# Transposes of attention probabilities in pairs of groups instead of one at a time

**Profile.** The page is one execution under the profiler, slowest core; times in us unless marked ns, Lnnn a source line. Parts: engine busy times, 40 slices in busy tenths (PEclk is TensorE's granted clock), DMA queues, the critical chain, the costliest instruction groups (busy, mean ns, idle before and its releaser), DMA issues.

```text
span 284.7 us, 5455 instructions
## 1 busy us (share of the span) xinstructions
PE 275.2 (97%) x2012; PEld 267.2 (94%) x2012; DVE 208.2 (73%) x701; ACT 177.8 (62%) x330; POOL 71.0 (25%) x69
## 2 busy tenths in 40 slices
PE   7999999989999999999999999999999999999895
PEld 6899999979999999999999999999999999998894
DVE  3887999988975599797675499797576586445753
ACT  1688898991675986540484986560393987422652
POOL 1030680296120193000110095000202077002010
DMA  6999524000700236000420155100240130000001
GB/s 184 356 287 373 197 66 167 2 1 2 229 2 34 70 123 230 3 2 0 157 77 2 53 168 172 61 2 1 96 137 2 37 112 2 0 3 0 0 12 64
DMA packets 22738, 24.81 MB, mean 87 GB/s; under 512 B 4020, under 2 KB 18872, under 8 KB 22712
## 3 DMA queue, kind: packets, MB, share of 16 engines
q1 hardware_dynamic: 21624, 24.20, 26.1%
q10 hardware_dynamic: 1088, 0.27, 0.4%
HBM read 22.37 MB, written 2.10 MB: 86 GB/s over the span
## 4 chain that ended last, share of the span: by engine, by line
PE 67%; DVE 12%; ACT 11%; DMA 5%; issue 3%; SPq 0%; DVEq 0%; ACTq 0%
PE acc L710 20%; PE s_ps L519 18%; PE e_ps L519 13%; PE e_ps L514 8%; PE acc L743 6%; DMA xl<-in_x_dram 3%; ACT e_ps L926 3%; ACT pt_hi L931 3%; DMA wT<-in_L_xattn_Wk_dram 2%; DVE pt_lo L1061 2%; ACT cT_hi L858 1%; DVE cT_lo L1092 1%; DVE pt_lo L1289 1%; ACT under L879 1%; DVE w1T L1101 1%
## 5 line engine op out<-in xcount | busy, mean ns | idle before, releaser
L710 PE MATMUL acc<-pt_hi,c_hi 128*128 128x256 f32 (+1 forms) x208 | 61.1, 294 | 0.0
L710 PE MATMUL acc<-pt_hi,c_lo 128*128 128x256 f32 (+1 forms) x208 | 58.8, 282 | 0.0
L710 PE MATMUL acc<-pt_lo,c_hi 128*128 128x256 f32 (+1 forms) x208 | 58.7, 282 | 0.0
L519 PE MATMUL s_ps<-cT_hi,qT_hi 128*128 128x400 f32 (+1 forms) x128 | 47.4, 371 | 1.4 <-DVE qT_lo L1056 1.1
L1061 DVE TENSOR_TENSOR pt_lo<-e_ps,pt_hi 128x512 fp32r<-128x512 f32 (+1 forms) x64 | 36.8, 586 | 13.6 <-ACT pt_hi L829 13.0
L457 POOL TENSOR_TENSOR c_lo<-c_raw,c_hi 128x1024 fp32r<-128x1024 f32 (+1 forms) x16 | 31.3, 1986 | 57.6 <-ACT c_hi L851 43.4
L519 PE MATMUL s_ps<-cT_hi,qT_lo 128*128 128x400 f32 (+1 forms) x128 | 44.2, 345 | 0.0
L519 PE MATMUL s_ps<-cT_lo,qT_hi 128*128 128x400 f32 (+1 forms) x128 | 44.2, 345 | 0.0
L829 ACT ACTIVATE pt_hi<-e_ps 128x512 fp32r<-128x512 f32 (+1 forms) x64 | 31.4, 508 | 20.2 <-PE e_ps L514 20.2
L1126 DVE CUSTOM_DVE_ANT_0 probs<-s_ps,mbias 128x402 f32<-128x402 f32 (+1 forms) x64 | 36.5, 570 | 6.2 <-issue 6.2
L496 POOL TENSOR_TENSOR xr<-xr,tb 128x256 f32<-128x256 f32 x16 | 11.9, 765 | 115.6 <-DVE xn L1183 115.6
(11 more groups left out here) (143 smaller groups left out, 588.5 us busy)
## 6 DMA issues: line engine op xcount, KB each, us to landing
cT_raw<-in_ctx_turned_dram SPq DMA_DIRECT2D x12, 512.0 KB, 5.2
c_raw<-in_ctx_dram SPq DMA_DIRECT2D x4, 1536.0 KB
xr<-in_x_dram SPq DMA_DIRECT2D x4, 512.0 KB, 4.3
out_dram<-xr SPq DMA_DIRECT2D x7, 256.0 KB, 2.1
mask_i<-in_mask_SxS_ik_dram SPq DMA_DIRECT2D x4, 400.2 KB, 8.5
xl<-in_x_dram SPq DMA_DIRECT2D x3, 512.0 KB, 4.1
w1raw<-in_L_ffn_W_dram SPq DMA_DIRECT2D x1, 1024.0 KB, 10.3
w2raw<-in_L_ffn_W_dram SPq DMA_DIRECT2D x1, 1024.0 KB, 12.4
```

The costliest lines, as they stand in the source:

```text
L519: ins = nc.tensor.matmul(ps, l, r, start=start and i == 0, stop=stop and i == len(parts) - 1)
L710: ins = nc.tensor.matmul(acc[h][:, d * D:(d + 1) * D], l, r, start=k == 0 and d == 0 and i == 0, stop=k == KT - 1 and d == DC - 1 and i == ...
```

**Old kernel.**

- time of the profiled execution: 286.47 us
- its span: 284.7 us
- TensorE matmul busy: 275.2 us (97%)
- VectorE busy: 208.2 us (73%)
- ScalarE busy: 177.8 us (62%)
- GpSimd busy: 71.0 us (25%)
- mean granted TensorE clock: 1.000
- transposes of `probs`, 208 matmuls: 32.0 us busy, 272 ns mean
- `pt_hi` of the groups, ScalarE, 64: 31.4 us busy, 508 ns mean
- `pt_lo` of the groups, VectorE, 64: 36.8 us busy, 586 ns mean
- masking of the scores, VectorE, 64: 36.5 us busy, 570 ns mean

**Reference program.**

```python
q = Q @ Wq + bq                      # Q is the layer norm of x, (4, 512, 256)
k = K @ Wk + bk                      # K = V = ctx, (4, 1601, 256)
v = V @ Wv + bv
scores = jnp.einsum('bqd,bkd->bqk', q, k) * scale
scores = jnp.where(mask == 0, -1e9, scores)
probs = jax.nn.softmax(scores, axis=-1)
attn = jnp.einsum('bqk,bkd->bqd', probs, v)
x = x + jnp.tanh(g_xattn[0]) * (attn @ Wo + bo)
...
x = x + jnp.tanh(g_ffn[0]) * ffn(layernorm(x))   # 256 -> 1024, gelu, -> 256
```

**Patch.** The groups T0 to T7 stand two at a time in front of scores 8, 10, 12 and 14; before, each stood alone in front of one of scores 8 to 15. In the product behind the scores, the other eight groups stand at four places instead of six. Every engine takes its order from these tables, so the evictions move too. No instruction is added or removed.

```diff
-SCORE = {n: [f"T{n - AHEAD}"] for n in range(AHEAD, NS)}
-KEY = [{0: ["T8"], 1: ["T11", "T10"], 2: ["T9"], 3: ["T12"], 5: ["T13", "T15"], 8: ["T14"],
+SCORE = {n: [f"T{n - AHEAD}", f"T{n - AHEAD + 1}"] if n % 2 == 0 else []
+         for n in range(AHEAD, NS)}
+KEY = [{0: ["T8", "T9"], 1: ["T11", "T10"], 3: ["T12", "T13"], 6: ["T14", "T15"],
         9: ["X0", "X1", "K0"], 11: ["K1"], 12: ["Q0"]},
        {1: ["K2"], 2: ["Q1", "K3"], 4: ["O0"], 5: ["N0"], 6: ["N1"], 9: ["N2"]}]
```

**Forecast.** The prediction took TensorE, busy 97% of the span, to bound the kernel; -0.6 us from fewer groups and +0.4 us from waits on masking, stated as near -0.3 us, gave 286.2 us, range 285.1 to 287.3.

**Outcome.** The edit hardly moved the run time (+0.47%).

The changed kernel takes 287.61 us (median of 20 runs, 287.13 to 289.18) against 286.53 us of the kernel before (20 runs); the ratio is 1.0047, 95% interval 1.0036 to 1.0059. It is slower by about half a percent and lies above the range that was forecast: the medians are 1.08 us apart, and the ratio stands for 1.35 us.

The account below looks back on a forecast made before the run.

Parts of the forecast that it names:

- Removing groups of transposes saves fixed cost, 24 times 0.025 us, -0.6 us: TensorE, scores and product behind them: 24 groups vanish, about 0.05 us fixed cost each, half counted, -0.6 us.
- The masking of score 8 comes behind two remainders, and score 10 waits 0.1 to 0.2 us in each of three batches, +0.4 us: VectorE, scores: masking ends at about 99.7 instead of 99.1, delaying the score that reuses its bank, +0.4 us.
- In the first batch about as much is lost as won: First batch's scores: about 0.5 us lost at score 10, about as much won from TensorE's present waits on masking.
- The product behind the scores in the first batch: Product stage of the first batch: the prediction gave it no cost of its own.
- The exponentials end before the product stage asks for them: Product behind the scores: exponentials still end before transposes T12 and T14 need them; no cost was counted.

**Why the prediction was wrong.**

The main cause: putting the transposes of two groups together at every second score also put their two remainders together on VectorE, ahead of the masking that frees a score's PSUM bank. There are two such banks, so score 10 needs the masking of score 8, and in each of batches 2 to 4 it now waits 0.30 us on TensorE. With only the groups at the scores paired the kernel took 287.51 us, and batches 2 to 4 took 186.60 us of it; with the same pairs and VectorE's order alone put back it took 286.23 us, and those batches 185.77. The kernel before took 286.28 us beside it, and 185.82 us for those batches. This makes 0.80 us of the loss; the rest lies in the first batch and is shown only in part.

- **"Removing groups of transposes saves fixed cost, 24 times 0.025 us, -0.6 us": this term was wrong, nearly nothing was saved.** The forecast took 0.05 us per group from a group of a single tile and charged half of it to every group. Two groups of four and two score products take 3.08 us before (95.87 to 98.95) and joined (96.10 to 99.18) alike: the first product after transposes takes 0.27 us to the next instead of 0.18, and a join removes one of these, but eight tiles take 0.79 us to their product where two times four take 0.70 or 0.71. Only joining a one-tile group to a full one saves, 0.07 us at the first place (98.95 to 101.75 is 2.80; joined, without a wait, 98.61 to 101.34 is 2.73) and 0.05 at the second (2.77 before, 2.72 in the changed kernel); the score stage as a whole became 0.05 to 0.07 us shorter, the wait taken out. In the product behind the scores, where only full groups were joined, the changed batches 2 to 4 took 0.02 to 0.05 us more up to the next stage's first matmul. With the pairs put on TensorE alone, batches 2 to 4 took 185.82 us, as before; in two of these batches a wait of 0.15 us for a masking stood where the first one-tile join would have saved. The Trainium skill, "TensorE: Matmul & The Clock Gate", section "Part 4: PE-mode transpose", gives about 275 ns for a transpose in one kernel's context; the rows agree with 272 ns as a duration. Back to back, eight take 0.79 us to the next product, 0.10 us each, because they overlap.
- **"The masking of score 8 comes behind two remainders, and score 10 waits 0.1 to 0.2 us in each of three batches, +0.4 us": the mechanism was right, its size was too small.** Masking ended 0.6 us later relative to TensorE, as forecast (0.70 instead of 0.10 us after the start of the transposes in front of score 10). Score 10 was ready 0.46 us after its transposes began and started after 0.76: a wait of 0.30 us, three times, +0.9 us. The forecast put score 10 at about 99.5; by the kernel before, whose transposes there start at 98.95, it is 98.95 + 0.46 = 99.41. It also left out the 0.06 us from the end of a masking to the start of the product that waits for it. A margin of some tenths between two starts needs both ends of it to within hundredths.
- **"In the first batch about as much is lost as won": wrong in the trace of the changed kernel, one trace each.** The two waits there were 0.55 and 0.47 us (gap to the next product less the 0.46 us of five tiles), where the kernel before had 0.38 and 0.23, read the same way; the scores took 0.38 us longer, and the whole first batch 0.58. The 0.38 isn't fixed: with only the score pairs changed, the scores of the first batch took 12.18 instead of 12.68 us, since VectorE didn't have to wait 0.69 us there for the load of the next inputs, and the whole first batch took 68.37 us, as in the kernel before.
- **The product behind the scores in the first batch: put at nothing, and it had a price.** The other 0.20 us came behind the scores. ScalarE took up the marking of the weights only behind the last pair of evictions, 9.04 us after the start of the product instead of 8.35. In all four traces with the product's groups moved it began after 9.04 to 9.38 us, and from the start of the product to the next batch's T0 the first batch took 56.31 to 56.61 us; in the four others these were 8.30 to 8.47 and 56.05 to 56.19. Three of the first four also began their transposes about 2 us later in the kernel, so these traces don't show by themselves that the marking is the cause.
- **"The exponentials end before the product stage asks for them": right.** The changed kernel's trace shows no wait of a transpose for an exponential. With only the product's groups moved, the kernel took 286.63 us against 286.40, a ratio within its uncertainty, and batches 2 to 4 grew by 0.08 us.

The terms of the forecast, -0.6 and +0.4 with nothing for the first batch, add up to -0.2 us and not to the "near -0.3" that it states; this changes nothing in the outcome.

The sum as measured in the two traces: -0.2 us from the score stages' joins (0.05 to 0.07 less in each of batches 2 to 4 once the wait of 0.30 is taken out), +0.1 from the product stages and what follows, +0.9 from the waits, +0.58 in the first batch, together about 1.4 us. The changed kernel's trace began its transposes 0.35 us sooner, so its last matmul starts 1.03 us later than before. The ratio of 1.0047 stands for 1.35 us, the medians for 1.08; the first batch and what stands before it vary too much between traces for a closer comparison.

**What to carry to other kernels.**

When one plan orders several engines, moving work on the engine that bounds moves it on all of them. Ask on each follower which instruction frees a buffer for the bounding engine, and what the new order puts ahead of it; those may keep an order of their own. After removing a wait, look for the next place with the same pattern before judging the idea, since the first wait may have hidden it.

**What was unexpected.**

- Joining a group of four transposes to another saved nothing that shows (3.08 us both ways); joining a one-tile group saved 0.05 to 0.07 us.
- Moving a single remainder behind its masking took away the wait at score 10 and brought one of 0.33 us at score 14 in the same batch; the kernel stayed at 287.69 us.
- Batches 2 to 4 repeat to 0.1 us between traces of kernels with the same VectorE order (185.77 to 185.90 us), while the first batch's score stage ranged from 11.76 to 13.25 us. Effects of tenths of a microsecond were read best in the later batches.
